# A streamed loop over the compacted edge lists, a second-power table of its own, and attribute loads on ScalarE's queue, in a four-layer graph network

## What was changed

- In the loop over a list, one chunk's gathers are issued ahead of the other chunk's scatters, and the gathers of the next pair's first chunk ahead of this pair's last scatters. Records are copied to a buffer of their own (`L`), so that the next load can overwrite `R`.
- For list 2 the rows of the new power go to a table of its own, `terms[3]`, and are not added to `series`; lists 3 to 5 still add. `terms[3]` is filled with zeros at the start, and the third layer loads it and adds it.
- In the third layer's edge network, the two attribute loads of a chunk go from SyncE's order of work to ScalarE's, two turns ahead.

```diff
@@ the fill at the start, ScalarE's queue
-                    for table in (terms[0], terms[2]):
+                    for table in (terms[0], terms[2], terms[3]):
@@ the loop over a list
-                tin, tout = terms[1 if k == 2 else 2 * (k % 2)], terms[2 * ((k + 1) % 2)]
+                tin, tout = terms[(1, 3, 0, 2)[k - 2]], terms[(3, 0, 2, 0)[k - 2]]
...
+                ADDED = k > 2
+                SENT = 16 * UL * (2 if ADDED else 1)
...
                     @block.sync
...
+                        def load(c, b, used):
+
+                            sp.wait_ge(ix_r[b], used)
+                            sp.wait_ge(rec_used[b], used)
...
+                        load(0, 0, 0)
                         with sp.Fori(0, pairs_of(sp)) as j:
...
+                            load(j * 2 + 1, 1, j)
+                            load(j * 2 + 2, 0, j + 1)
...
                     @block.gpsimd
...
+                        def gathers(b, n):
...
+                        def scatters(b, n):
...
+                                if ADDED:
                                     pool.indirect_dma_start(out=series, out_offset=at, in_=TR[b][:, u * TW:u * TW + C], in_offset=None,
                                                             compute_op=ALU.add).then_inc(sent[b], 16)
+
+                        gathers(0, 0)
+                        with pool.Fori(0, pairs_of(pool)) as j:
+                            gathers(1, j)
+                            scatters(0, j)
+                            gathers(0, j + 1)
+                            scatters(1, j)
                         pool.drain()
...
                     @block.vector
...
+                        indices(0, 0, 0)
                         with dve.Fori(0, pairs_of(dve)) as j:
...
+                            indices(j * 2 + 1, 1, j)
+                            main(j * 2, 0, j)
+                            indices(j * 2 + 2, 0, j + 1)
+                            main(j * 2 + 1, 1, j)
@@ the edge network, SyncE
-                                sp.wait_ge(a_T[b], q)
-                            sp.dma_start(r3(AR[b])[:, :, 0:1 + ATTR], chunk_rows(pay, c)[:, :, RCNT:HEAD + ATTR]).then_inc(a_in[b], 16)
-                            sp.dma_start(r3(AR[b])[:, :, 1 + ATTR:], chunk_rows(pay, c)[:, :, HEAD:HEAD + ATTR]).then_inc(a_in[b], 16)
-                            if exists(CHUNKS, m, k - 2):
                                 sp.wait_ge(o_r[b], q)
                             sp.dma_start(r3(D[b]), chunk_rows(series, c)).then_inc(d_in[b], 16)
                             sp.dma_start(r3(B0[b]), chunk_rows(base_src, c)).then_inc(d_in[b], 16)
+                            sp.dma_start(r3(D2[b]), chunk_rows(terms[3], c)[:, :, 0:C]).then_inc(d_in[b], 16)
@@ the edge network, VectorE
-                            ch.link(dve.tensor_tensor(out=r3(H[b]), in0=r3(D[b]), in1=rows(swap[:, :], U), op=ALU.add))
+                            ch.link(dve.tensor_tensor(out=H[b][:, :], in0=D[b][:, :], in1=D2[b][:, :], op=ALU.add))
+                            ch.link(dve.tensor_tensor(out=r3(H[b]), in0=r3(H[b]), in1=rows(swap[:, :], U), op=ALU.add))
@@ the edge network, ScalarE
+                    def load_attr(m, k):
+                        if exists(CHUNKS, m, k):
+                            c, b, q = 2 * m + k, k % 2, m + k // 2
+                            if exists(CHUNKS, m, k - 2):
+                                act.wait_ge(a_T[b], q)
+                            act.dma_start(r3(AR[b])[:, :, 0:1 + ATTR], chunk_rows(pay, c)[:, :, RCNT:HEAD + ATTR]).then_inc(a_in[b], 16)
+                            act.dma_start(r3(AR[b])[:, :, 1 + ATTR:], chunk_rows(pay, c)[:, :, HEAD:HEAD + ATTR]).then_inc(a_in[b], 16)
+
                     def turn(m, k):
+                        load_attr(m, k + 2)
```

More of the change, by code:

```diff
@@ L99, in gnn @@
     srcs_pad = nc.dram_tensor("sorted_src", [E + 2], f32).ap()
-    terms = [nc.dram_tensor(f"terms{i}", [NR, TW], f32).ap() for i in range(3)]
+    terms = [nc.dram_tensor(f"terms{i}", [NR, TW], f32).ap() for i in range(4)]
     series = nc.dram_tensor("series_by_place", [NR, C], f32).ap()
@@ L383, in _ @@
                     ins.then_inc(head_ready, 1)
-                    act.wait_ge(filled, 16 * (2 * 2 + 4 + len(lists)))
+                    act.wait_ge(filled, 16 * (2 * 3 + 4 + len(lists)))
                 @block.tensor
@@ L1544, in gnn @@
                 lin, lout = lists[k], lists[k + 1]
-                tin, tout = terms[1 if k == 2 else 2 * (k % 2)], terms[2 * ((k + 1) % 2)]
+                tin, tout = terms[(1, 3, 0, 2)[k - 2]], terms[(3, 0, 2, 0)[k - 2]]
                 nm = f"k{k}_"
                 tl = lambda n, shape, dt=f32: [sb(f"{nm}{n}{b}", shape, dt) for b in range(2)]
-                R, prv_own, nxt_own = tl("rec", [P, UL, 4]), tl("prev", [P, UL, 1]), tl("next", [P, UL, 1])
+                R, L, prv_own, nxt_own = tl("rec", [P, UL, 4]), tl("next_rec", [P, UL, 4]), tl("prev", [P, UL, 1]), tl("next", [P, UL, 1])
                 G, M, TR = tl("g", [P, UL * TW]), tl("m", [P, UL * TW]), tl("tr", [P, UL * TW])
@@ L1554, in gnn @@
                 fits, pairs_f = sb(nm + "fits", [1, T // 2]), sb(nm + "pairs_f", [1, 1])
[L1555 to L1558, removed]
+                rows_in, ix_r, rec_used, got, m_r, mT, mk_r, s_r, l_r, s_back, t_r, l_sent, sent = (sems(nm + n) for n in (
+                    "rows_in", "indices", "rec_used", "gathered", "messages", "mT", "maskT", "scanned", "list_rows", "back", "rows", "list_sent", "sent"))
+                pl, dl, z_r = sem(nm + "indices_link"), sem(nm + "link"), sem(nm + "zero")
+                ADDED = k > 2
+                SENT = 16 * UL * (2 if ADDED else 1)
                 g3 = lambda a: a[:, :].rearrange("p (u f) -> p u f", u=UL)
@@ L1563, in _ @@
                     def _(sp):
-                        with sp.Fori(0, pairs_of(sp)) as j:
[L1565 to L1570, removed]
+                        def load(c, b, used):
+                            sp.wait_ge(ix_r[b], used)
+                            sp.wait_ge(rec_used[b], used)
+                            for buf, shift, w_ in ((R, 1, 4), (prv_own, 0, 1), (nxt_own, 2, 1)):
+                                sp.dma_start(buf[b][:, :, :], lin[bass.ds(c * CL + shift, CL), 0:w_]
+                                             .rearrange("(u p) f -> p u f", p=P)).then_inc(rows_in[b], 16)
@@ L1572, in _ @@
+                        load(0, 0, 0)
+                        with sp.Fori(0, pairs_of(sp)) as j:
+                            load(j * 2 + 1, 1, j)
+                            load(j * 2 + 2, 0, j + 1)
                     @block.gpsimd
                     def _(pool):
[L1574 to L1594, removed]
@@ new lines, in gathers @@
+                        def gathers(b, n):
+                            pool.wait_ge(ix_r[b], n + 1)
+                            pool.wait_ge(m_r[b], n)
+                            pool.sem_inc(pool_went_on, 1)
+                            for u in range(UL):
+                                pool.indirect_dma_start(out=G[b][:, u * TW:(u + 1) * TW], out_offset=None, in_=tin,
+                                                        in_offset=bass.IndirectOffsetOnAxis(ap=gix[b][:, u:u + 1], axis=0))\
+                                    .then_inc(got[b], 16)
@@ new lines, in scatters @@
+                        def scatters(b, n):
+                            pool.wait_ge(l_r[b], n + 1)
+                            pool.sem_inc(pool_went_on, 1)
+                            for u in range(UL):
+                                pool.indirect_dma_start(out=lout, out_offset=bass.IndirectOffsetOnAxis(ap=lix[b][:, u:u + 1], axis=0),
+                                                        in_=L[b][:, u, :], in_offset=None,
+                                                        bounds_check=E, oob_is_err=False).then_inc(l_sent[b], 16)
+                            pool.wait_ge(t_r[b], n + 1)
+                            pool.sem_inc(pool_went_on, 1)
+                            for u in range(UL):
+                                at = bass.IndirectOffsetOnAxis(ap=tix[b][:, u:u + 1], axis=0)
+                                pool.indirect_dma_start(out=tout, out_offset=at, in_=TR[b][:, u * TW:(u + 1) * TW],
+                                                        in_offset=None).then_inc(sent[b], 16)
+                                if ADDED:
@@ L1605, in _ @@
                         dve.wait_ge(z_r, 1)
-                        K = 2 * 8
-                        with dve.Fori(0, pairs_of(dve)) as j:
[L1608 to L1639, removed]
-                            assert ch.n == K, ch.n
@@ new lines, in _, with indices @@
+                        KP, KM = 2, 6
+                        def indices(c, b, n):
+                            ch = Chain(dve, pl, c * KP)
+                            dve.wait_ge(rows_in[b], n * 48 + 48)
+                            own_, dst_, w_ = R[b][:, :, 0], R[b][:, :, 1], R[b][:, :, 2]
```

(54 more changed lines are left out.)

## What the kernel has to compute

```python
def _L1_gnn_ref(x, edge_src, edge_dst, edge_w, t):        # N_SUB = 4, M_TERMS = 20
    scale = -(t[0] / N_SUB)
    def A_apply(v):
        return scale * jax.ops.segment_sum(edge_w[:, None] * v[edge_dst], edge_src, num_segments=n)
    def substep(v, _):
        def taylor(carry, k):
            term, acc = carry
            term = A_apply(term) / k
            return ((term, acc + term), None)
        (_, acc), _ = jax.lax.scan(taylor, (v, v), ks)
        return (acc, None)
    out, _ = jax.lax.scan(substep, x, None, length=N_SUB)
    return out

def _L2_gnn_ref(x, edge_index, edge_attr, u, batch, W1, b1, W2, b2):
    row = edge_index[0]
    seg_sum = jax.ops.segment_sum(edge_attr, row, num_segments=N)
    seg_max = jax.ops.segment_max(edge_attr, row, num_segments=N)
    cnt = jax.ops.segment_sum(jnp.ones((edge_attr.shape[0], 1), edge_attr.dtype), row, num_segments=N)
    seg_mean = seg_sum / jnp.maximum(cnt, 1.0)
    seg_max = jnp.where(cnt > 0, seg_max, 0.0)
    h = jnp.concatenate([seg_sum, seg_max, seg_mean, u[batch]], axis=1)
    h = jax.nn.relu(h @ W1 + b1)
    return h @ W2 + b2
```

## Where the time went without the edit

| what | value |
|---|---|
| measured time, median of 3 (lowest to highest) | 4705.12 us (4696.44 to 4706.55) |
| the profiled execution's own time, and its span | 4696.1 us, 4694.3 us |
| mean granted TensorE clock of the span | 0.61 |
| busy over the span: PE, DVE, ACT, GpSimd | 57%, 62%, 21%, 71% |
| list 2, 2757 to 3133 us (376 us): busy PE, DVE, GpSimd | 72.78, 46.70, 268.96 us; DMA share 0.17 |
| list 3 and the first scatters of list 4, 3133 to 3270 us (92 and 45 us): busy GpSimd | 54.22 and 24.28 us |
| third layer's edge network, 3395 to 3860 us (465 us): busy PE, DVE, ACT, GpSimd | 268.25, 250.78, 38.66, 233.90 us; DMA share 0.39 |
| patch over list 2, 3860 to 3990 us (130 us): busy GpSimd | 100.75 us |
| fourth layer, 3990 to 4694 us (704 us): busy GpSimd | 550.76 us |

### One profiled run, no edit

The page is one execution under the profiler, slowest core; times in us unless marked ns, Lnnn a source line. Parts: engine busy times, 40 slices in busy tenths (PEclk is TensorE's granted clock), DMA queues, the critical chain, the costliest instruction groups (busy, mean ns, idle before and its releaser), DMA issues. The chain is left out here.

```text
span 4694.3 us, 50586 instructions
## 1 busy us (share of the span) xinstructions
PE 2673.4 (57%) x9742; PEld 1674.3 (36%) x9742; DVE 2899.6 (62%) x6730; ACT 977.8 (21%) x2625; POOL 3313.0 (71%) x2584
## 2 busy tenths in 40 slices
PE   5725778777767676628888842211455550245554
PEld 3313444444445454425565532211333330022222
DVE  8965777777779999948999941111355540144443
ACT  0002222222223333314444410000000000022221
POOL 6777888888867777728888857765145558788887
PEclk9977888888865655555555555555555555555555
DMA  6112323332345555535555521111034432211211
GB/s 176 21 35 51 63 61 63 63 63 60 65 94 125 124 125 124 125 65 106 116 113 110 114 41 14 13 13 11 3 69 83 84 77 18 28 41 41 42 40 34
DMA packets 836344, 318.55 MB, mean 68 GB/s; under 512 B 762871, under 2 KB 779105, under 8 KB 836053
## 3 DMA queue, kind: packets, MB, share of 16 engines
q1 hardware_dynamic: 674489, 240.35, 22.4%
q0 software_dynamic: 157840, 61.28, 9.8%
q10 hardware_dynamic: 3978, 16.54, 1.2%
HBM read 178.86 MB, written 144.05 MB: 69 GB/s over the span
## 5 line engine op out<-in xcount | busy, mean ns | idle before, releaser
L716 POOL DMA_INDIRECT out_rows<-l_o,l_ixe x400 | 486.0, 1215 | 286.2 <-issue 285.9
L820 PE MATMUL banks<-place,sort_hiT 125*125 125x400 f32 x800 | 404.5, 639 | 56.7 <-DVE sort_hiT L772 53.1
L695 PEld LDWEIGHTS banks<-w_sb,n_z 128*125 128x125 f32 x1600 | 315.9, 305 | 137.9 <-issue 124.9
L709 POOL DMA_INDIRECT c_g<-qs_dst_by_edge,c_ixj x200 | 273.0, 1365 | 115.4 <-issue 115.4
L703 POOL DMA_INDIRECT t_g<-h_by_edge,t_ix x200 | 250.6, 1253 | 144.1 <-ACT t_ix L1484 88.3
L2238 PE MATMUL banks<-ident,l_h 125*64 125x125 f32 x400 | 92.4, 412 | 456.1 <-DVE l_h L219 456.1
L695 PE MATMUL banks<-w_sb,n_z 128*125 128x64 f32 x1600 | 333.9, 395 | 0.0
L358 POOL DMA_INDIRECT xq<-in_x,src_i x200 | 250.2, 1251 | 99.8 <-issue 99.8
L1110 POOL DMA_INDIRECT sorted_edges<-rec,c_ixp x200 | 261.8, 1309 | 61.5 <-issue 60.9
L716 POOL DMA_INDIRECT list<-lrec,t_list_at x200 | 257.2, 1286 | 61.0 <-issue 60.7
L703 POOL DMA_INDIRECT c_words<-node_words,c_ixd x200 | 253.4, 1267 | 61.0 <-issue 61.0
(11 more groups left out here) (380 smaller groups left out, 7309.2 us busy)
## 6 DMA issues: line engine op xcount, KB each, us to landing
n_x<-in_x SPq DMA_DIRECT2D x100, 224.0 KB
n_xb<-in_x SPq DMA_DIRECT2D x100, 224.0 KB
out_rows<-n_o SPq DMA_DIRECT2D x100, 224.0 KB
sort_src<-in_src_pad SPq DMA_DIRECT2D x50, 244.1 KB
sort_hi<-hi_by_edge SPq DMA_DIRECT2D x50, 244.1 KB
terms<-zeros ACTq DMA_DIRECT2D x2, 5943.4 KB
out_rows<-l_o,l_ixe POOLq DMA_INDIRECT x400, 3.9
terms<-t_tr SPq DMA_DIRECT2D x50, 127.0 KB
```

The lines of the kernel that those rows point to most:

```text
L695: ins = pe.matmul(bank[7][0:P, (h * U + u) * C:(h * U + u + 1) * C], self.Z[h][:, tile_at(u)], w4_sb[:, :], start=False, stop=h * U + u == ...
L709: pool.indirect_dma_start(out=rows_sb[:, u * f:(u + 1) * f], out_offset=None, in_=table, in_offset=bass.IndirectOffsetOnAxis(ap=ix[:, u:u ...
L716: pool.indirect_dma_start(out=table, out_offset=bass.IndirectOffsetOnAxis(ap=ix[:, u:u + 1], axis=0), in_=rows_sb[:, u * f:(u + 1) * f], i ...
L820: ins = pe.matmul(self.sel[0:P, a, 0:HALF], self.hiT[b][:, i * P:(i + 1) * P], place[:, a * HALF:(a + 1) * HALF], start=True, stop=True)
```

## Expected

The prediction took GpSimd's issuing to bound the lists and, after the change, TensorE's turn the edge network. From 4705 us, less 154 (lists) and 126 (edge network), plus 5 (fill), it forecast 4430 us, range 4390 to 4490.

## Timing with the edit

The kernel now needs 2.8% less time.

The changed kernel takes 4568.68 us (median of 4, 4567.74 to 4571.71) against 4703.05 us before: a ratio of 0.9717, 95% interval 0.97 to 0.9734. It is 134 us faster; 275 us were forecast, and 4568.68 lies above the range of 4390 to 4490 us.

What follows compares the result with a forecast made beforehand.

Steps and rivals of the forecast that it cites:

- GpSimd's issues are the pace of the lists: Lists 2 to 5: GpSimd's issuing of indirect DMAs sets the pace; without adds and waits the lists save 154 us.
- The additional fill of 6.8 MB costs up to 5 us: Start of the kernel: filling the additional table with zeros may cost up to 5 us.
- With loads two turns ahead the turn itself, 6.2 to 6.6 us, should set the pace: Edge network: TensorE's wait for attributes goes and its turn sets the pace; 465 us for 50 chunks become about 335.
- the rival: Edge network and lists: fuller DMA and other delays make the kernel slower, about 4725 us; chance of slower 0.02.
- The third load of 500 rows as one more VectorE sum of 0.4 us: Edge network: VectorE gets one more sum of 0.4 us a chunk, next to TensorE's turn, which should set the pace.
- The way to the other side: Edge network 3 us a chunk slower by third load and fuller DMA, lists bring little: about 4725 us; slower 0.02.

## Looking back

### Why the prediction was wrong

The main cause of the outcome is a gain in the lists, cut down by a loss in the edge network. GpSimd's issuing in the lists fell by 159.5 us from the first gather of list 2 to the gather behind list 5 (565.2 to 405.7 us), and the edge network grew by 34.5 us (464.1 to 498.6), because its DMAs of 125 partitions each run on five of the 16 DMA engines (five completion writes each), those five were nearly full, and the change gave them a seventh DMA a chunk. With the same seven DMAs cut at partition 112, so that more engines take part, the kernel took 4404.33 us instead of 4568.68, and a chunk 5.92 us instead of 9.21; cut at partition 115, which leaves 92% of the pieces on five engines, it took 4567.9 us.

- **GpSimd's issues are the pace of the lists: right.** A pair of list 2 without its eight adds and without waits was put at 36 us; 36.2 us were measured. The split holds too: with the adds put back the lists took 112.9 us more, where 48 adds of 2.3 us are 110. List 2 gave 143.6 us (141 forecast), list 3 16.7 (16), lists 4 and 5 took 0.8 more (3).
- **The additional fill of 6.8 MB costs up to 5 us: too high.** List 2's first gather stands at 2755.2 us, 2756.0 before. The fill runs beside GpSimd's own 200 gathers: its last packets start at 148 us (112 before), the gathers go on to 355 us.
- **"With loads two turns ahead the turn itself, 6.2 to 6.6 us, should set the pace": this step failed.** The step put TensorE's wait of 148.6 us for attributes down to the order of SyncE's issues alone, and no term of its sum stood for the DMA engines, which were left to the rival. With the attributes on ScalarE's queue that wait fell to 21.8 us, and VectorE waited 187.2 us for a store instead. The chunk went from 8.65 to 9.21 us. The order was only a part of it: with the same six DMAs and the attributes on ScalarE's queue a chunk took 7.88 us, with the order of before and more DMA engines 7.50 us. Either alone misses 6.2 us; both together, even with the seventh DMA, give 5.92 us. There GpSimd's four scatters (5.96 us) set the pace, not TensorE's turn. TensorE's clock does not explain the slower chunk: the kernel without the table's load and sum ran at a granted clock of 0.53 with 7.88 us, the kernel before at 0.56 with 8.65 us.
- **The third load of 500 rows as one more VectorE sum of 0.4 us: mis-sized.** Its price was its own DMA. Leaving out that load and its sum, and putting the adds of list 2 back, changed a chunk from 9.21 to 7.88 us and the stage by 69 us. So the second-power table, with 112.9 us saved in the lists, nets 44 us.
- **The way to the other side:** the prediction named a fuller DMA that slows the edge network, at 3 us a chunk. That way came about in kind, with 0.56 us a chunk, and the lists outweighed it by far.

Four things in the trace of before could have warned. SyncE's issue of a load took 0.27 us after a pause, and those behind it in the row up to 1.63 us. SyncE waited only 57.7 of 420 us. Each DMA left five completion writes. And five engines of 16 are a share of 31.3%, while SyncE's queue alone had 35.4%; with seven DMAs a chunk the two queues had 38.5%, and with the table's load left out again 38.3%, so 35.4% was already close to the most that was seen with DMAs of 125 partitions.

The Trainium skill, "DMA: Bandwidth & Descriptors", section "Issuing engines are not separate DMA queues", says that DMAs started from ScalarE, SyncE or GpSimd run on the same 16 engines, and that another issuer saves only issue time. The runs agree as to the engines: with seven DMAs the move to ScalarE's queue brought 0.46 us of 9.67 a chunk. With six DMAs it brought 0.77 us of 8.65. In the kernel before SyncE's six issues of one chunk had taken 0.27, 0.58, 1.63, 1.27, 0.75 and 1.34 us, together 5.84, so the saving can be issue time; whether the earlier start of the loads has a share in it no run shows.

### What to carry to other kernels

Before work is moved from an engine to a DMA, ask how many DMA engines that DMA runs on: count its completion writes, and look whether issues in a row grow long (here 1.2 to 2.5 us, against 0.27 us after a pause). Where the number of partitions is not a multiple of 16, cutting the DMA into a part that is one and a rest can be worth more than the change at hand: here 164 us with not a byte less to move. A wait that is moved away from one DMA can come back at another as long as the engines behind both are full: here 148.6 us for attributes became 187.2 us for a store.

### What the runs showed of the hardware

- A DMA of 125 partitions from SyncE or ScalarE leaves five completion writes (4.8 to 4.9 counted, a few records are missing), 112 and 13 together 28.2, 115 and 10 together 14.4, as if 5, 16 + 13 and 5 + 10 engines served them.
- The mean price of a row piece on the five engines, an estimate from the chunks (time x 5 / pieces): 9.21 us with 3500 pieces gives 13.2 ns, 7.88 us with 3000 gives 13.1 ns. With the cut at 115 an engine of the five has 672 pieces (3220/5 + 280/10, if the ten of the small part include the five) in 9.12 us, 13.6 ns. How the price depends on size is open: the trace records 18 ns for a packet of 256 bytes, 14 for 132 and 13 for 128, but these times overlap, since together they come to 38.5% of 16 engines, and five are 31.3%.
- The time that SyncE spends on one issue grew from 0.27 us to 2.5 us and more when the engines behind it were full, and fell to 0.8 us for two once more engines shared the pieces; read by itself, it looks like SyncE's own cost.
- With the cut at 112 TensorE's mean granted clock in the stage was 0.68, against 0.51 in the changed kernel: 102 of 290 us at 2.4 GHz, against 6.8 of 451 us, the rest at 1.2 GHz. TensorE was busy for 74% of the stage (207.78 of 281 us) instead of 58% (267.56 of 461).
